# Expert layer: the down products of a tile one step later in TensorE's order

### What is the reference?

```python
x = x + L0_ffn(L0_cond(x, side, side, w0, u0, cond))          # first layer
h = L1_cond(x, side, side, w1, u1, cond)                      # input of the experts
# L1_ffn:
logits = h @ gate_w.T
rw = softmax(logits)
_, sel = top_k(sigmoid(logits), 4)
w = rw[sel] / sum(rw[sel])
cw_large = zeros(T, 32).at[rows, sel].add(w)
cw_small = zeros(T, 16).at[rows, sel // 2].add(w)
def moe(h, Wg, Wu, Wd, cw):
    g = einsum('th,ehi->eti', h, Wg)
    u = einsum('th,ehi->eti', h, Wu)
    a = silu(g) * u * cw.T[:, :, None]
    return einsum('eti,eih->th', a, Wd)
out = x + moe(h, Wg, Wu, Wd, cw_large) + 0.05 * moe(h, cWg, cWu, cWd, cw_small)
```

### What does the change do?

The down products of tile t-1, at the end of step t, become those of tile t-2. The step still turns the hidden rows of tile t-1 in the middle of the gate products. ScalarE's copy of the down result follows by one step, and so does the add that GpSimd waits to issue; there is one more step at the end, which holds only the last tile's down products and copy. No instruction of arithmetic is added or dropped. The core of the diff:

```diff
             end = look(eng, S["tile_end"], 0, E, LISTED)
-            step(0, 0, prev=False)
-            for n in range(1, XS):
+            step(0, 0, prev=False, older=False)
+            step(0, 1, older=False)
+            for n in range(2, XS):
                 step(0, n)
...
             step(end // XS, 0, t=end, nxt=False, mid=False)
+            step(end // XS, 1, t=end + 1, nxt=False, mid=False, prev=False)
...
# TensorE
-                if prev:
-                    e_prev = look(pe, S["tile_expert"], t - 1, 0, E - 1)
-                    slot_prev = e_prev % SLOTS
+                if older:
+                    e_old = look(pe, S["tile_expert"], t - 2, 0, E - 1)
+                    slot_old = e_old % SLOTS
...
-                if prev:
-                    pe.wait_ge(d_low, done(e_prev + 1))
-                    pe.wait_ge(al_done, done(t))
-                    pe.wait_ge(y_done, done(t - 2))
-                    products(ps_y[1 - par][:], ah[:, 1 - par, :], al[:, 1 - par, :], down(d_hi, slot_prev), down(d_lo, slot_prev),
-                             2, stacked=ah[:, 1 - par, 2 * P:3 * P]).then_inc(down_done, 1)
+                if older:
+                    pe.wait_ge(d_low, done(e_old + 1))
+                    pe.wait_ge(al_done, done(t - 1))
+                    pe.wait_ge(y_done, done(t - 3))
+                    products(ps_y[par][:], ah[:, par, :], al[:, par, :], down(d_hi, slot_old), down(d_lo, slot_old),
+                             2, stacked=ah[:, par, 2 * P:3 * P]).then_inc(down_done, 1)
...
# ScalarE
-                if prev:
-                    act.wait_ge(down_done, done(t))
-
-                    act.wait_ge(added[(n - 1) % XS], (four + (n - 1) // XS) * 16 + 16)
-                    nc.scalar.activation(y[:, (n - 1) % XS, :], ps_y[1 - par][:], ACT.Copy).then_inc(y_done, 1)
+                if older:
+                    act.wait_ge(down_done, done(t - 1))
+                    if mid:
+                        act.wait_ge(added[(n - 2) % XS], (four + (n - 2) // XS) * 16 + 16)
+                        to_row = y[:, (n - 2) % XS, :]
+                    else:
+                        for half in range(0, XS, 2):
+                            act.wait_ge(added[(n - 2 - half) % XS], four * 16 + (0 if half == 0 else 16))
+                        to_row = y[:, bass.ds((t + XS - 2) % XS, 1), :].rearrange("p a c -> p (a c)")
+                    nc.scalar.activation(to_row, ps_y[par][:], ACT.Copy).then_inc(y_done, 1)
```

More of the change, by code:

```diff
@@ L1498, in down, with step @@
                 return lambda k: w[:, bass.ds(slot, 1), k, :].rearrange("p a n -> p (a n)")
-            def step(four, n, t=None, nxt=True, prev=True, mid=True):
+            def step(four, n, t=None, nxt=True, prev=True, mid=True, older=True):
                 t, par = four * XS + n if t is None else t, n % 2
```

### What did one profiled run look like?

The page is one execution under the profiler, slowest core; times in us unless marked ns, Lnnn a source line. Parts: engine busy times, 40 slices in busy tenths (PEclk is TensorE's granted clock), DMA queues, the critical chain, the costliest instruction groups (busy, mean ns, idle before and its releaser), DMA issues.

```text
span 1122.0 us, 27070 instructions
## 1 busy us (share of the span) xinstructions
PE 934.3 (83%) x5991; PEld 763.4 (68%) x6017; DVE 767.9 (68%) x1597; ACT 690.7 (62%) x1196; POOL 628.0 (56%) x660
## 2 busy tenths in 40 slices
PE   4988788928999999841999999998998979998893
PEld 4988688914455555431888788887887868787683
DVE  6999799828899999963634746455556376555741
ACT  4988688958888888732634646454555365455631
POOL 3789799825477777754354445444444534444431
PEclk9999899969999999965999999999999999999997
DMA  6354423040111101118965775859576568767542
GB/s 207 134 192 149 161 87 142 31 169 11 39 39 38 39 30 39 39 39 223 286 139 128 181 174 113 218 121 232 117 179 175 120 165 222 183 151 197 118 63 28
DMA packets 107492, 143.51 MB, mean 128 GB/s; under 512 B 14848, under 2 KB 64896, under 8 KB 107296
## 3 DMA queue, kind: packets, MB, share of 16 engines
q1 hardware_dynamic: 87248, 98.88, 28.0%
q0 software_dynamic: 20176, 43.84, 20.6%
HBM read 112.22 MB, written 30.46 MB: 127 GB/s over the span
## 4 chain that ended last, share of the span: by engine, by line
PE 41%; issue 6%; DVEq 2%; DVE 2%; SPq 1%; DMA 1%; ACT 1%; ACTq 0%; POOL 0%; POOLq 0%
PE ps_e_gate L1486 4%; PE ps_rows_T L1477 4%; PE ps_e_gate L1488 4%; PE ps_e_gate L1487 4%; PE ps_e_out L1486 4%; PE ps_e_up L1486 4%; PE ps_e_up L1487 4%; PE ps_e_up L1488 4%; PE ps_e_out L1488 3%; PE ps_e_out L1487 3%; PE ps_hidden_T L1513 2%; PE ps_e_out L1490 2%; PE ps_e_out L1491 1%; DVEq L1312 1%; DMA e_stage_down<-in_L_ffn_Wd 1%
## 5 line engine op out<-in xcount | busy, mean ns | idle before, releaser
L1438 POOL DMA_INDIRECT out<-s_x,e_target x80 | 132.0, 1649 | 226.6 <-issue 160.0
L1422 POOL DMA_INDIRECT s_x<-rows,e_index x81 | 92.2, 1138 | 74.9 <-POOL e_index L1419 70.9
L1580 ACT ACTIVATE s_x<-ps_e_out 128x512 f32<-128x512 f32 x80 | 47.3, 591 | 114.5 <-PE ps_e_out L1491 113.5
L1486 PE MATMUL ps_e_gate<-e_gate_up_high,e_rows_T_high 128*128 x320 | 113.6, 355 | 0.0
L973 POOL DMA_INDIRECT lists<-token_of,place x64 | 78.2, 1222 | 49.8 <-DVE place L1108 34.1
L960 POOL TENSOR_TENSOR hidden_ln<-hidden,s_ln 128x512 f32<-128x512 f32 x64 | 83.6, 1318 | 39.9 <-DVE hidden L1040 24.3
L1599 DVE TENSOR_TENSOR e_gate_up_low<-e_stage_gate_up,e_gate_up_high (+1 forms) x64 | 61.4, 960 | 58.6 <-ACT e_gate_up_high L1551 34.9
L1488 PE MATMUL ps_e_gate<-e_gate_up_high,e_rows_T_low 128*128 x320 | 99.6, 311 | 0.0
L1487 PE MATMUL ps_e_gate<-e_gate_up_low,e_rows_T_high 128*128 x320 | 99.6, 311 | 0.0
L1486 PE MATMUL ps_e_up<-e_gate_up_high,e_rows_T_high 128*128 x320 | 99.4, 311 | 0.0
L1487 PE MATMUL ps_e_up<-e_gate_up_low,e_rows_T_high 128*128 x320 | 99.1, 310 | 0.0
(11 more groups left out here) (217 smaller groups left out, 3124.8 us busy)
## 6 DMA issues: line engine op xcount, KB each, us to landing
e_stage_gate_up<-in_L_ffn_Wg SPq DMA_DIRECT2D x32, 384.0 KB, 6.3
e_stage_gate_up<-in_L_ffn_Wu SPq DMA_DIRECT2D x32, 384.0 KB, 7.4
s_x<-in_gate_T SPq DMA_DIRECT2D x16, 512.0 KB, 5.2
s_x<-in_up_T SPq DMA_DIRECT2D x16, 512.0 KB, 5.0
s_x<-in_down_T SPq DMA_DIRECT2D x16, 512.0 KB, 4.8
e_stage_down<-in_L_ffn_Wd SPq DMA_DIRECT2D x32, 256.0 KB, 5.1
e_stage_down<-in_L_ffn_Wd SPq DMA_DIRECT2D x64, 128.0 KB, 5.7
key<-in_side_T SPq DMA_DIRECT2D x16, 256.0 KB, 5.2
```

The lines of the kernel that those rows point to most:

```text
L1422: nc.gpsimd.indirect_dma_start(x[:, n, :], None, S["rows"], bass.IndirectOffsetOnAxis(idx[:, n:n + 1], 0), bounds_check=TOKENS + P - 1).th ...
L1438: nc.gpsimd.indirect_dma_start(S["out"], bass.IndirectOffsetOnAxis(to[:, n:n + 1], 0), y[:, n, :], None, bounds_check=TOKENS + P - 1, oob_ ...
L1486: nc.tensor.matmul(out, lhs_hi[:, at], rhs_hi(k), start=(k == 0), stop=False)
```

### How long did it take before?

| | before |
|---|---|
| time, median of 3 runs | 1125.05 us |
| profiled execution: its own time, and its span | 1123.7 us, 1122.0 us |
| TensorE matmuls busy | 934.3 us (83%) |
| VectorE busy | 767.9 us (68%) |
| ScalarE busy | 690.7 us (62%) |
| GpSimd busy | 628.0 us (56%) |
| granted TensorE clock, mean | 0.956 |

### What did the forecast say?

The prediction took TensorE to bound the expert layer. From 1125 us it took off 20 us of waiting ahead of the down products and 1 us at the end, giving 1104 us, range 1096 to 1116 us.

### What happened to the run time?

Run time went down by 4.5%.

The changed kernel takes 1075.02 us (median of 4 runs, 1072.26 to 1076.70), against 1125.04 us before: a ratio of 0.9553, with a 95% interval of 0.9533 to 0.9573. The forecast was 1104 us, with a range of 1096 to 1116 us. The direction was right; the gain, 50 us, is more than double the 21 us that were counted.

What follows compares the result with a forecast made beforehand.

Steps and rivals of the forecast that it cites:

- the 21 us that were counted: Whole predicted gain: 20 us of waiting ahead of the first down matmul, and 1 us at the end.
- what the wait was: Before the first down matmul: 25.7 us in 28 times, taken as waiting for low hidden rows that VectorE makes late.
- how much would be swallowed: Down products asking a step later: VectorE's mean lag of 0.92 us mostly costs nothing; 20 of 25.7 us counted gained.
- the 5.7 us that had been set aside: Rest of the 25.7 us, not counted: late VectorE or ScalarE may hold up the turning or next gate products.
- the cost of loops and branches, which the change leaves: Before the turning of the next rows: 24.6 us idle in 39 times, expected to stay.
- the adds: GpSimd's adds wait longer ahead of gathers; rows 0.2 us late on 40 steps, nothing gained: 1133 us; slower 0.05.
- the end: Last loop pass: one down product shorter, the 3.63 us wait after it stays; 1 us gained.

### Why the prediction had the direction right and the size wrong

**The main cause.** In the kernel before, TensorE waited at the end of each step for the low hidden rows of the tile turned in that same step. That one wait cost twice: 30.3 us of standstill of the array between the up and the down products, and most of 40.5 us between the down products and the next turning of rows, where table loads and branches lay open. (Both gaps are measured from the starts of matmuls, over 78 steps.) In the changed kernel they are 1.0 and 22.6 us. With the changed kernel's order kept and only this wait put back, the time was 1135.7 us against 1075.0 us, and the two gaps measured 34.6 and 48.9 us. So the whole gain comes from no longer waiting there, not from the new order as such.

**Right: what the wait was.** The prediction took the idle time ahead of the first down matmul, most of it without a named releaser, for the wait on the low hidden rows. The timeline shows it (rows made at 862.97 us, down products begun at 863.22 us), and putting the wait back brought it back. A detail was misread: VectorE has seven instructions of low weights for each expert, not six (224 for 32 experts in the trace).

**Too small: how much would be swallowed.** The prediction counted 20 of the 25.7 us of this wait that the profile lists. By starts there were 30.3 us, and 1.0 us is left, so 29.3 us were gained. VectorE's lateness did appear at other places, as 5.1 us ahead of the turning and 1.7 us ahead of the up products, against the 5.7 us that had been set aside.

**Wrong: the step that failed.** The prediction took the 24.6 us ahead of the turning for "the cost of loops and branches, which the change leaves", and so put their gain at nothing. It was 17.9 us: by starts that gap fell from 40.5 to 22.6 us, and of what is left 18.3 us are new waits (13.2 us for gathered rows, 5.1 us for their low parts). The work was there, but that it lay open was the wait's doing. It is table loads, branches and address arithmetic for the next step, which TensorE's instruction stream can do while the array still multiplies, if it is ahead. The wait was an instruction of that stream and used up the lead: the stream finished with the down products' instructions 0.23 to 0.53 us after the array had begun them, and in the changed kernel 1.06 to 1.41 us before (medians after even and odd steps). Before, steps whose rows were ready over 1 us ahead paid 0.07 us there, and steps whose rows were over 0.5 us late paid 1.06 us. After the change the profile shows 0.7 us of such idle time. Moving the table loads of every second step ahead of the wait, in the kernel before, took the gap after even steps from 12.2 to 1.4 us; the time fell only to 1120.2 us, since 8.4 us came back in the other gaps.

**Right as a mechanism, not as the outcome: the adds.** The prediction's way to a slower kernel was that adds which wait a step longer hold up the gathers in GpSimd's queue. That happened: TensorE waited 13.2 us in 8 times for gathered rows. Issuing the gathers one tile further ahead of the adds brought the time to 1065.7 us, 9.4 us less. Beside a gain of 50 us this price did not make the kernel slower.

**Right in size, by luck: the end.** The prediction counted 1 us, since the last loop pass would be shorter by a down product and the wait after it would stay. From the start of the last down products in the loop, at 1098.67 us before and 1052.72 us after, to the end of the span took 23.3 us and takes 22.3 us. But that pass has its eight down matmuls in both kernels, and it was the wait after it that fell, from 3.63 to 2.66 us. From the turning behind that wait to the end it is 17.7 us before and 17.6 us after.

**The sum.** The spans differ by 47.0 us. The gap ahead of the down products gave 29.3 us and that after them 40.5 - 22.6 = 17.9 us, those new waits already taken off; the end gave 1.0 us. The first gate product of the experts began 2.1 us sooner, of which 1.1 us can be seen ahead of the changed part, where GpSimd issues the clearing of the output's spare rows at 514.05 us before and at 512.94 us after. One down product fewer in the loop is 1.9 us. That makes 52.2 us, and some 5 us are lost again. The last section shows where most of these may lie.

### What carries over to other kernels?

A semaphore wait that is an instruction of the engine's own stream can cost more than the time that the array stands still; here it cost about as much again behind it. Look also at the "issue" time a little later, at the next loads, branches and address work, and order the steps by how late the awaited thing came: if that idle time grows with the lateness, it may belong to the wait, and a run with that wait moved tells. A product moved to a place where its operand is long ready gains both, but whatever is released by it moves as well, so look at what stands behind that in the same queue.

### What did the runs show of the hardware that I had not expected?

- The lead of TensorE's instruction stream is short. In the changed kernel it finishes with the down products' instructions 1.06 to 1.41 us (medians) before the array begins them. A table load takes the stream 0.30 us at the median and up to 1.2 us. Two more of them in a step cost 52.8 us over the 80 steps even in the changed kernel, 0.66 us a step, and 63.5 us, or 0.79 us a step, in the kernel before.
- In the kernel before, a wait that ended 0.5 to 1 us *ahead* of the array's need was still followed by 0.31 us of idle time (mean of 22 steps), after the eight down matmuls behind it.
- In the changed kernel TensorE stood still for 3.49 us, up to 762.75 us, waiting for rows. From 762.90 us the granted clock was 0.50 for 3.41 us, the lower of its two levels (1.2 of 2.4 GHz). By windows of 5 us (length, TensorE's busy time and matmuls, granted clock, DMA share, GB/s):

```profile
755.00:760.00 5.00, 4.25 (x25) 1.00 1.14 258
760.00:765.00 5.00, 2.25 (x10) 0.79 1.07 367
765.00:770.00 5.00, 5.00 (x29) 0.87 0.88 161
```

The gate matmuls started 0.27 us apart there, in place of 0.147 us. From 540 to 940 us the trace has four such stretches of 3.41 us after, and one before. What is missing from 1.00 in those 400 us adds up to 7 us of full clock after and 2 us before, about as much as the sum in the section on the prediction misses; that the time went there was not tested.
